# Chunk 1's first seven decays in PSUM, with z and the conv earlier, in an eight-core Mamba and expert kernel

## The diff under test

The decays of chunk 1's states 0 to 6 go to PSUM: 0 and 1 to two banks of the old ring, 2 to 6 one after the other through `ps_y`, each after the scan of the one before. `dA` keeps the other nine, and ScalarE makes the sixteen in a new order. Three pairs of B in chunk 0 and one in chunk 1 are spread by TensorE. z of chunk 0 is computed right behind `x_in`, into `ps_b`, and its silu is taken straight from there; the conv of chunk 1 comes ahead of the sums; ScalarE's work for chunk 1 inside chunk 0's exps is cut into two blocks (silu behind state 7, softplus behind state 11), with one table load more. The four tables are replaced.

```diff
-DVE_AT = {"scan 0": -10.5, "scan 1": -9.5, "scan 2": -7.5, "scan 3": -6.5, "read 0": -5.75, "read 1": -4.3333,
...
-          "scan 6": -0.5, "read 5": -0.25, "read 6": 0.2, "scan 7": 0.4, "read 7": 0.6, "scan 8": 0.8,
...
+DVE_AT = {"scan 0": -10.5, "scan 1": -9.5, "read 0": -8.6667, "read 1": -8.3333, "scan 2": -7.6667,
+          "read 2": -7.3333, "scan 3": -6.5, "read 3": -5.75, "scan 4": -5.25, "scan 5": -4.25,
+          "scan 6": -3.6667, "read 4": -3.3333, "read 5": -2.6667, "scan 7": -2.3333, "add_quad 0": -0.75,
+          "scan 8": -0.5, "scan 9": -0.25, "scan 10": 0.5, "read 6": 1.3333, "read 7": 1.6667, "read 8": 2.2,
...
-POOL_AT = {"rsqrt 1 0": 3.5, "split_lo 3": 5.5, "rsqrt 2 0": 7.5, "split_lo 4": 8.5, "second 0": 9.5,
...
+POOL_AT = {"split_lo 2": 1.5, "rsqrt 1 0": 7.25, "split_lo 3": 7.5, "split_lo 4": 7.75, "second 0": 11.3333,
+           "rsqrt 2 0": 11.6667, "first 0": 12.25, "split_lo 5": 12.5, "first 1": 12.75, "first 2": 13.25,
...
+DECAYS = [list(range(16)), [0, 1, 7, 2, 8, 9, 3, 10, 4, 11, 12, 5, 13, 6, 14, 15]]
...
-    DA_RING, STAGE_RING, B_RING = 15, 3, 4
+    STAGE_RING, B_RING, B_SPREAD = 3, 4, 3
+    LATE, DA_RING = range(7, NS), NS - 7
...
+        def decay_bank(c, n):
+
+            return ps_dA[n % DA0_RING] if c == 0 else (ps_u[1], ps_g[1])[n] if n < 2 else ps_y
...
+            sp.dma_start(win_sb[:, DI:2 * DI], win[:, DI:2 * DI]).then_inc(winz_loaded, DMA)
             sp.dma_start(taps.rearrange("p k d -> p (k d)"), conv_rows.to_broadcast([P, TAPS * DI])).then_inc(taps_loaded, DMA)
-            sp.dma_start(win_sb[:, DI:2 * DI], win[:, DI:2 * DI]).then_inc(winz_loaded, DMA)
...
+            z(0)
+            wake(4, ps_y)
             dt_first(0)
...
-            spread_b(1)
+            spread_b(0, 1)
+            spread_b(0, 2)
             spread_c(0, 1)
-            z(0)
+            conv()
             for q in range(NQ):
...
-                elif n >= DA_RING:
-                    act.wait_ge(scanned, NS + n - DA_RING + 1)
+                elif n < 2:
+                    act.wait_ge(scanned, NS - 1 + n)
+                elif n == 2:
+                    act.wait_ge(y_zeroed, 1)
+                elif n not in LATE:
+                    act.wait_ge(scanned, NS + n)
                 for t in range(NT):
-                    dst = ps_dA[n % DA0_RING][:, t * L + 1:(t + 1) * L] if c == 0 else dA[:, n % DA_RING, t, 1:L]
+                    dst = dA[:, n - LATE.start, t, 1:L] if c and n in LATE else decay_bank(c, n)[:, t * L + 1:(t + 1) * L]
...
+            diag(0)
+            silu_x(0, 0)
+            silu_z(0)
+            silu_x(0, 1)
...
-                if n == 8:
+                if n == 7:
                     nc.scalar.preload_act_table_set("silu_and_others")
                     for t in range(NT):
                         silu_x(1, t)
-                    silu_z(0)
+                    nc.scalar.preload_act_table_set("exp_and_others")
+                if n == 8:
+                    high_bc()
+                if n == 9:
+                    rows_bc()
+                if n == 11:
                     softplus(1)
-                if n == 10:
-                    high_bc()
                 if n == 12:
-                    rows_bc()
+                    copy_b(1, 0)
-            copy_z(1)
-            for e in range(3, 5):
-                split_hi(e)
-            for n in range(NS):
+            copy_z()
+            for n in DECAYS[1]:
                 exps(1, n)
+                if n in (1, LATE.start):
+                    split_hi({1: 3, LATE.start: 4}[n])
...
             gate(0)
+            dve.wait_ge(y2_ready, 1)
+            nc.vector.memset(both(ps_y[:, :])[:, :, 0:1], 0.0).then_inc(y_zeroed, 1)
...
             dt_x(1)
-            split_lo(2)
```

More of the change, by code:

```diff
@@ L31 @@
 PACKED = _at
-PE_AT = {"spread_c 2": -1.5, "spread_c 3": 0.1667, "spread_c 4": 0.3333, "spread_c 5": 4.25, "spread_c 6": 4.75,
[4 rows of a table removed]
-DVE_AT = {"scan 0": -10.5, "scan 1": -9.5, "scan 2": -7.5, "scan 3": -6.5, "read 0": -5.75, "read 1": -4.3333,
[7 rows of a table removed]
[L50 to L54, removed]
-POOL_AT = {"rsqrt 1 0": 3.5, "split_lo 3": 5.5, "rsqrt 2 0": 7.5, "split_lo 4": 8.5, "second 0": 9.5,
[5 rows of a table removed]
+PE_AT = {"spread_c 2": -2.5, "sum_quad 0": 0.25, "spread_c 3": 1.6667, "spread_c 4": 1.8333, "spread_c 5": 3.25,
[3 rows of a table added]
+DVE_AT = {"scan 0": -10.5, "scan 1": -9.5, "read 0": -8.6667, "read 1": -8.3333, "scan 2": -7.6667,
[7 rows of a table added]
+ACT_AT = {"split_hi 5": 1.5, "split_down 0": 8.3333, "split_hi 6": 8.6667, "split_down 1": 10.3333,
+          "split_down 2": 10.6667, "turned_h": 11.2, "split_hi 7": 11.4, "relu 0": 11.6, "split_down 3": 11.8,
+          "relu 1": 12.3333, "relu 2": 12.6667, "relu 3": 13.5, "high_x": 15.5, "split_down 4": 16.5,
+          "take_sum": 17.5, "split_down 5": 20.5, "split_down 6": 21.5, "split_down 7": 24.5}
+POOL_AT = {"split_lo 2": 1.5, "rsqrt 1 0": 7.25, "split_lo 3": 7.5, "split_lo 4": 7.75, "second 0": 11.3333,
[5 rows of a table added]
+DECAYS = [list(range(16)), [0, 1, 7, 2, 8, 9, 3, 10, 4, 11, 12, 5, 13, 6, 14, 15]]
 def placed(table, start, end):
@@ L108, in build @@
         wdt = sb("wdt", [P, NT, DI])
-        bc_raw = sb("bc_raw", [BC, L])
+        bc_raw = sb("bc_raw", [XP, L])
         wout_sb = sb("wout_sb", [P, NT, DM])
@@ L208, in build @@
             sem("xnT_ready"), sem("conv_done"), sem("z_done"), sem("xc_ready"), sem("sz_ready"))
-        z_copied = sem("z_copied")
+        z_copied, y_zeroed = sem("z_copied"), sem("y_zeroed")
         xproj_done, bc_ready, dt_done = sem("xproj_done"), sem("bc_ready"), sem("dt_done")
@@ L241, in split_turn, with loads_of @@
             return (e - SPLITS.start // 2) % NE
+        def loads_of(q):
+            return len([k for k in range(B_SPREAD, q + 1) if k != NQ and k % B_RING == q % B_RING])
         def since(eng, s, value):
@@ L275, in store_bc @@
                 sp.wait_ge(bc_rows[c], 1)
-                sp.dma_start(bc_dram[c, :, :], bc_raw[:, :]).then_inc(bc_stored, DMA)
+                sp.dma_start(bc_dram[c, :, :], bc_raw[0:BC, :]).then_inc(bc_stored, DMA)
                 sp.wait_ge(bc_stored, DMA * (c + 1))
@@ L301, in _ @@
             store_bc(0)
-            for q in range(2, B_RING):
+            for q in range(B_SPREAD, B_RING):
                 load_b(0, q)
@@ L313, in _ @@
             store_bc(1)
-            for q in range(B_RING):
+            for q in range(1, B_RING):
                 load_b(1, q)
@@ L357, in conv @@
                 pe.wait_ge(xnT_ready, NCH)
-                pe.wait_ge(z_copied, 1)
+                pe.wait_ge(b_copied, B_SPREAD)
                 pe.wait_ge(wconv_made, TAPS)
@@ L369, in z @@
                 pe.wait_ge(winz_loaded, DMA)
[L370 to L374, removed]
+                if c:
+                    pe.wait_ge(b_copied, B_SPREAD + 1)
                 for t in range(NT):
-                    last = mm(ps_m[:, tile(t)], win_sb[:, DI + t * P:DI + (t + 1) * P],
+                    last = mm((ps_b, ps_m)[c][:, tile(t)], win_sb[:, DI + t * P:DI + (t + 1) * P],
                               xnT[:, c, TAPS - 1:], start=True, stop=True)
@@ L384, in x_proj @@
                 pe.wait_ge(wdt_ready, 1)
-                since(pe, dt_ready, 2 * NT * c)
+                since(pe, xc_ready, 2 * NT * c)
                 last = mm(ps_m[0:XP, 0:L], xproj_sb[:, k, :], xc[:, c, tile(k)], start=(k == 0), stop=(k == NT - 1))
@@ L407, in dt_second @@
             def dt_second():
-                pe.wait_ge(xc_ready, 2 * NT)
+                pe.wait_ge(bc_rows[1], 1)
                 for k in range(NT):
@@ L421, in spread, with spread_b @@
                 last.then_inc(s, 1)
[L423 to L428, removed]
+            def spread_b(c, q):
+                pe.wait_ge(bc_ready, c + 1)
+                if c:
+                    pe.wait_ge(dt_ready, NT * NCH)
+                elif q == 0:
+                    pe.wait_ge(sz_ready, 1)
+                elif q == 1:
+                    pe.wait_ge(dt_ready, NT)
+                spread((ps_b, ps_y, ps_m)[q] if c == 0 else ps_m, c, 2 * q, b_spread)
             def spread_c(c, q):
@@ L443, in sum_y @@
                 if q == 0:
-                    pe.wait_ge(dt_ready, NT)
+                    pe.wait_ge(b_copied, 2)
                     pe.wait_ge(diag_made, NT)
@@ L455, in sum_quad @@
                 if r == 0:
-                    pe.wait_ge(y2_ready, 1)
+                    pe.wait_ge(scanned, NS + LATE.start)
                 pe.wait_ge(quad_added, r + 1)
@@ L483, in ffn1 @@
                     pe.wait_ge(hT_ready, c + 1)
+                if f == 0 and c == 0:
+                    pe.wait_ge(scanned, NS + 2)
                 mm(dst[:, 0:L], w1_sb[:, blk(f)], hT[:, :], start=True, stop=True).then_inc(ffn1_done, 1)
@@ L594, in _ @@
             turn1(1)
-            spread_b(0)
+            spread_b(0, 0)
             spread_c(0, 0)
```

(92 more changed lines are left out.)

## What the kernel has to compute

```python
def _mamba(x, ...):                      # DI = 256, 16 states
    xi, z = jnp.split(x @ in_proj_w.T, 2, axis=-1)
    xc = silu(depthwise_conv(xi, 4 taps) + conv_b)
    dt, B, C = split(xc @ x_proj_w.T)
    dt = softplus(dt @ dt_proj_w.T + dt_proj_b)
    dA = exp(dt[..., None] * A)          # the decays, one plane for each of 16 states
    dBx = dt[..., None] * B[:, :, None, :] * xc[..., None]
    h_t = dA_t * h_(t-1) + dBx_t         # the scan, 256 steps
    y = einsum('bdn,bn->bd', h_t, C_t)   # the read, summed over the states
    return ((y + D * xc) * silu(z)) @ out_proj_w.T
x = x + _mamba(layernorm1(x));  f = relu(layernorm2(x) @ w1 + b1) @ w2 + b2
x = layernorm(x0 + x + f)                # x0: the input
for wg, wu, wd in 8 experts:             # every row through every expert
    acc += (silu(x @ wg) * (x @ wu)) @ wd
return layernorm(x + acc)
```

## Where the time went without the edit

| | before |
|---|---|
| median of 3 runs | 173.07 us |
| profiled execution, own time | 170.97 us |
| its span, slowest core (core 3) | 169.2 us |
| span of the eight cores | 164.5 to 169.2 us |
| busy: PE / VectorE / GpSimd / ScalarE | 139.2 / 125.7 / 105.7 / 87.1 us |
| chain that ended last | GpSimd 42%, issue 16%, PE 13%, VectorE 2% |
| granted TensorE clock, mean of core 3 | 0.966 |

### Profiler output for the unedited kernel

How to read it: one execution, slowest core, us unless ns; L and a number is a source line. 1 busy time by engine, 2 the same in 40 slices (tenths; PEclk the granted TensorE clock), 3 DMA queues, 4 the chain that set the end, 5 groups by cost and what they waited for, 6 DMA issues and landing times.

```text
span 169.2 us, 2620 instructions; the slowest of 8 cores (164.5 to 169.2 us)
## 1 busy us (share of the span) xinstructions
PE 139.2 (82%) x861; PEld 114.1 (67%) x861; DVE 125.7 (74%) x210; ACT 87.1 (51%) x165; POOL 105.7 (62%) x83
## 2 busy tenths in 40 slices
PE   7748699599584788399799598899979999999980
PEld 5536465464332667289697496587869999999980
DVE  2396893969996999999999997873167655676642
ACT  4367993989489992012321111807733665555520
POOL 1554629999977999999999994694970030010001
PEclk9978999789999999959999999999999999999998
DMA  5894295369439991074000000000000000000011
GB/s 111 142 252 165 50 196 171 92 146 256 136 51 215 271 200 70 16 180 120 0 6 0 0 0 0 0 4 0 0 0 4 2 0 0 4 0 2 4 31 31
DMA packets 11693, 12.37 MB, mean 73 GB/s; under 512 B 1240, under 2 KB 7576, under 8 KB 11680
## 3 DMA queue, kind: packets, MB, share of 16 engines
q1 hardware_dynamic: 11376, 12.09, 29.2%
q10 hardware_dynamic: 304, 0.11, 0.4%
HBM read 11.87 MB, written 0.33 MB: 72 GB/s over the span
## 4 chain that ended last, share of the span: by engine, by line
POOL 42%; issue 16%; PE 13%; DVE 2%; ACT 1%; POOLq 1%; DVEq 0%; ACTq 0%
POOL state L1158 20%; POOL w_lo L1183 8%; POOL state L1165 6%; POOL wd_lo L1190 5%; PE ps_m L533 1%; POOL rstd L1134 1%; PE ps_g L509 1%; PE ps_g L505 1%; PE ps_u L509 1%; PE ps_u L506 1%; PE ps_g L506 1%; PE ps_u L505 1%; PE ps_m L535 1%; PE ps_m L534 1%; DVE state L927 1%
## 5 line engine op out<-in xcount | busy, mean ns | idle before, releaser
L1158 POOL TENSOR_TENSOR state<-u,b_rep 128x512 f32<-128x512 f32 x31 | 48.7, 1591 | 6.8 <-DMA b_rep<-bc_dram 5.4
L764 ACT ACTIVATE sg<-ps_g 128x512 f32<-128x512 f32 x32 | 19.1, 597 | 46.5 <-PE ps_g L509 45.2
L1024 DVE TENSOR_TENSOR hm<-sg,ps_u 128x512 f32<-128x512 f32 x32 | 21.8, 680 | 16.4 <-PE ps_u L509 11.3
L927 DVE TENSOR_TENSOR_SCAN state<-dA,state 128x512 f32<-128x512 f32 x16 | 26.9, 1680 | 2.7 <-POOL state L1158 2.7
L1134 POOL TENSOR_TENSOR rstd<-ve,minus_half 128x2 f32<-128x2 f32 x8 | 5.6, 696 | 30.8 <-DVE ve L856 30.3
L505 PE MATMUL ps_g<-x_hi,w_lo 128*128 128x256 f32 x64 | 20.6, 322 | 3.4 <-DVE hm L1024 3.0
L1183 POOL TENSOR_TENSOR w_lo<-w_stage,w_hi 128x1024 fp32r<-128x1024 f32 x8 | 21.1, 2636 | 3.5 <-ACT w_hi L752 3.5
L1190 POOL TENSOR_TENSOR wd_lo<-w_down,wd_hi 128x512 fp32r<-128x512 f32 x8 | 10.7, 1358 | 13.8 <-ACT wd_hi L758 13.8
L451 PE MATMUL ps_y<-state,ident 128*128 128x512 f32 x32 | 15.8, 612 | 3.5 <-DVE state L935 3.5
L509 PE MATMUL ps_g<-x_lo,w_hi 128*128 128x256 f32 x64 | 18.1, 283 | 0.0
L506 PE MATMUL ps_g<-x_hi,w_hi 128*128 128x256 f32 x64 | 18.0, 282 | 0.0
(11 more groups left out here) (170 smaller groups left out, 341.7 us busy)
## 6 DMA issues: line engine op xcount, KB each, us to landing
b_rep<-bc_dram SPq DMA_DIRECT2D x14, 256.0 KB, 6.1
w_stage<-wg SPq DMA_DIRECT2D x8, 256.0 KB, 5.8
w_stage<-wu SPq DMA_DIRECT2D x8, 256.0 KB, 6.3
w_down<-wd SPq DMA_DIRECT2D x8, 256.0 KB, 8.0
state<-conv_rows SPq DMA_DIRECT2D x1, 512.0 KB, 7.7
w_sb<-w SPq DMA_DIRECT2D x2, 256.0 KB, 7.0
xf<-x SPq DMA_DIRECT2D x2, 128.0 KB, 3.7
win_sb<-win SPq DMA_DIRECT2D x2, 128.0 KB, 6.5
```

The lines of the kernel that those rows point to most:

```text
L764: fn(sg[:, p % 2, :], ps_g[p % 2][:, :], ACT.Silu).then_inc(silu_ready, 1)
L927: nc.vector.tensor_tensor_scan(state[:, n, :], decay, state[:, n, :], 0.0, ALU.mult, ALU.add).then_inc(scanned, 1)
L1024: tt(hm[:, p % 2, :], sg[:, p % 2, :], ps_u[p % 2][:, :], ALU.mult).then_inc(hm_ready, 1)
L1158: tt(both(state[:, n, :]), both(u[:, c, :]), twice(b_rep[:, q % B_RING, tile(n % 2)]), ALU.mult).then_inc(w_ready, 1)
```

## Expected

VectorE and GpSimd, both full and slowing each other through chunk 1's scans, set the pace, with TensorE close behind. 173.1 - 3.2 (decays) - 2.5 (front) + 1 (bank) + 1 (TensorE) = 169.4, taken as 169.2 us, range 165.5 to 173.0.

## On the chip

The changed kernel took 164.5 us (median of 4 runs, 163.3 to 174.2), the kernel before beside it 173.3 us. On 173.07 us that is 165.4 us (163.9 to 166.8).

A forecast was written before the change was run, and what follows sets the result against it.

The forecast's parts named there:

- the earlier front: Before chunk 1's scans: part of GpSimd's 5.4 us DMA waits for B and two VectorE waits go, about 2.5 us.
- the decays in PSUM: Chunk 1's scans: seven read decays from PSUM, 0.46 us less each, 3.2 us on VectorE, GpSimd's similar saving overlapping.
- the single bank: Chunk 1's decays 2 to 6 can't be made ahead, so VectorE may wait at each, 1 us lost in all.
- The rival (175 us): Front held up 2 us by z; bank and later GpSimd root cost chunk 0's norms 5 us; slower by over 1%: 0.13.
- TensorE takes a part back: Chunk 1's looser scan stretch: TensorE's spare 1.84 us is less than the gain, so 1 us ends in its queue.

## Afterwards

### Why the direction was right and the size by half too small

Forecast 169.2 us (165.5 to 173.0), measured 164.5 us against 173.3 us, ratio 0.955. On 173.07 us that is 165.4 us (163.9 to 166.8), 0.1 us below the lower end of the range: 7.7 us faster where 3.9 us were forecast. The forecast's terms were 2.5 us for the earlier front, 3.2 us for the decays in PSUM, and 1 us each given back to the single bank and to TensorE.

**The main cause is the earlier front.** Put into the old kernel alone (z early, three pairs of B spread by TensorE, conv ahead of the sums, ScalarE's work for chunk 1 in two blocks) it took 167.6 us, ratio 0.967 (0.958 to 0.976): 5.7 us of the 7.7 us. Taken out of the changed kernel alone it left 171.4 us, ratio 0.988 (0.977 to 0.999): 5.7 us again. The forecast gave it 2.5 us; this is the term that was mis-sized. It rested on two waits of VectorE (1.63 us for ScalarE, 1.44 us for GpSimd ahead of chunk 1's first scan). But on that same core, the slowest, VectorE waited 4.5 us in all between chunk 0's first and last scan, 1.71 and 0.95 us of it because GpSimd had itself waited 3.33 us for the first B out of DRAM; with the 1.44 us this makes 5.9 us. With the front changed alone 0.4 to 1.0 us of them are left, by core. Beside this the first scan begins earlier: with the old front it begins later than 19 us on 12 of 28 traced cores, with the new one on none of 32 (means 18.6 and 17.7 us). What this part is worth in time was not run alone.

The wait for that first B was 0 to 3.33 us, by core, longest on the cores with the longest spans. Still, most of the gain is not the slow cores' alone: the median core's span fell by 4.3 us and the slowest core's by 5.2 us. It is the third pair of B that works mainly on the slow cores: spread by TensorE in the old kernel, and nothing else, it brought 2.4 us (ratio 0.986), with 2.9 us on the slowest core's span and 1.0 us on the median core's, since the wait moved to ScalarE's block (1.63 to 2.30 us) and to TensorE (0.81 us). Which of the other pieces of the front (z, conv, two blocks, chunk 1's first pair) brings the rest was not tried one by one.

**Decays in PSUM: 3.2 us forecast, about 1 to 2 us measured, neither clear of the noise.** That scans and GpSimd's terms slow each other was right: the terms fell from 48.7 to 39.6 us in sum in the changed kernel. It takes both, an operand in SBUF and the company. Before, chunk 1's last scan reads its decay from SBUF too, while GpSimd is idle, and takes what a PSUM scan takes:

```profile
103.64 1.22 DVE L927 TENSOR_TENSOR_SCAN state<-dA,state 128x512 f32<-128x512 f32 x1 [1.22 <-POOL state L1158]
```

The Trainium skill, page "SBUF — State Buffer", section Terms, says that VectorE and GpSimd contend for a shared pair of SBUF ports which one of them holds for a whole instruction; its page "GPSIMD Engine Reference", section 8 (Key points), adds that a VectorE instruction with two SBUF inputs is one that contends. The traces agree: input terms of 1.27 us beside PSUM scans, up to 2.22 us beside SBUF scans.

The shorter work came too: with the old tables chunk 1's scans are 2.4 to 3.1 us shorter in sum. What failed is the step from less work to less time. Alone the decays gave a ratio of 0.988 (0.975 to 1.001). On top of the front they took 0.967 to 0.961, intervals that overlap; in the traces they bring the start of chunk 0's experts 2.0 us forward and give 1.4 us of it back up to the second half of the experts.

**The tables: no term of the sum, and they can't be priced alone.** The four tables say where chunk 1's pieces of work go between those of chunk 0; the new ones put ten of chunk 1's scans instead of seven ahead of the first expert half. With front and decays they moved the ratio from 0.961 to 0.955 and the slowest span from 163.9 to 162.5 us; the intervals overlap, so this gain is not shown by the times. With the decays back in SBUF the same tables made it 171.3 us where the front alone took 167.6 us; with the old front they changed nothing (0.988 with and without them). The decays matter most as what makes this order bearable: without them the new kernel goes from 0.955 to 0.986, intervals that do not overlap. Together decays and tables took 0.967 to 0.955, 2.0 us with intervals that overlap too, where the forecast's 3.2 us less what it gave back made 1.2 us.

**The single bank: 1 us forecast, hardly anything measured.** Decays 2 to 6 go one after the other through one PSUM bank, `ps_y`. VectorE waited 0.23 us in all for a decay there on the slowest core of the changed kernel, 0.56 us with the old tables, as other work stands between these scans.

**The rival (175 us) happened in small.** It had z, put ahead of the dt products, hold up the front by 2 us, and the reciprocal root of chunk 0's first norm, behind eight input terms on GpSimd instead of four, cost 5 us. z did not hold up the front: by kernel, the median start of the first scan is 17.4 to 18.4 us with z early and 17.9 to 19.5 us without. The root cost VectorE 1.69 us (before 0.56 us), not 5; but 5.33 us with the old front.

**TensorE takes a part back: right.** The forecast gave 1 us for it, since TensorE had only 1.84 us free in the looser of two stretches of chunk 1's scans. It is full there now, and the chain that ends last is now 47% TensorE, 9% GpSimd. Part of this is its clock:

```profile
68.00:70.00 2.00, 0.64 (x6) 0.60 (x7) 2.00 (x6) 1.90 (x2) 2.00 (x2) 1.00 0.00 0
70.00:72.00 2.00, 0.82 (x7) 0.54 (x5) 1.97 (x4) 0.00 (x0) 0.21 (x1) 0.64 0.00 0
72.00:74.00 2.00, 2.00 (x10) 2.00 (x11) 2.00 (x4) 0.59 (x1) 0.00 (x0) 0.50 0.00 0
74.00:76.00 2.00, 2.00 (x7) 1.12 (x5) 2.00 (x3) 0.00 (x1) 0.00 (x0) 0.50 0.00 0
76.00:78.00 2.00, 2.00 (x12) 1.85 (x11) 0.62 (x1) 0.39 (x1) 0.00 (x0) 0.66 0.00 0
```

These are windows of 2 us of the changed kernel (columns: stretch, length, busy time of TensorE, weight loads, VectorE, ScalarE, GpSimd, then the granted clock). TensorE was busy for 1.46 of the 4 us from 68 to 72 us, ahead of the experts, which then start at half clock (1.2 of 2.4 GHz) and stay there up to about 77.4 us: 5.7 us at half speed, 2.8 us more than at full speed. On cores 0, 3 and 4, those with the longest spans, the clock is at half for 6.8 us in all, on the other five for 3.4 us. With the old tables and all else as in the changed kernel it stayed at 1.00 there on all cores, and the experts started on it at 66 us; the kernel before lost about 1 us here on its slowest core. So the new order pays for its gain with a slower TensorE at the start of the experts.

### What to carry to other kernels

Add up every wait of the engine on the path before you price a change that removes them, not the two largest beside the change. When the metric is the slowest of several cores, read a DMA wait and the start of a stage on all of them, and in more than one execution: a wait that varies by 3 us costs its longest case, and one traced execution can be a quick one. Two full engines that slow each other are worth separating, but price the result at the next point where another engine must start, and expect a part to be given back behind it. An order of work and the buffers that it needs are one change: taken apart, each half may look useless or harmful.

### Seen of the hardware, unexpected

- A 128x512 scan takes 1.21 to 1.22 us with its decay in PSUM and, with GpSimd idle, 1.22 us with its decay in SBUF; beside GpSimd's SBUF products it took up to 2.29 us.
- At the same place of the program, in one execution, GpSimd's wait for a 256 KB read of B out of DRAM was 0 on one core and 3.33 us on two others.
- In the front of the kernel before, TensorE makes the dt products at half speed on all eight cores (1.06 us for two 128x256 products); with z and four idle matmuls ahead it takes 0.59 us on all eight. The row of the granted clock shows the half on seven of the eight: on core 6 it says 1.00 while the pairs take 1.06 us.
